# Biases of a fused attention and mixture-of-experts kernel: value bias written to PSUM by ScalarE, query and output bias as one wide product per bank

**Profiler page.** How to read it: one execution, slowest core, us unless ns; L and a number is a source line. 1 busy time by engine, 2 the same in 40 slices (tenths; PEclk the granted TensorE clock), 3 DMA queues, 4 the chain that set the end, 5 groups by cost and what they waited for, 6 DMA issues and landing times.

```text
span 1780.9 us, 30317 instructions
## 1 busy us (share of the span) xinstructions
PE 1601.2 (90%) x11005; PEld 1390.0 (78%) x11005; DVE 997.1 (56%) x3034; ACT 915.3 (51%) x1692; POOL 965.7 (54%) x730
## 2 busy tenths in 40 slices
PE   4999999877999998688998999999999999999920
PEld 4565776665556776578998999999999999999920
DVE  5453147778751468656644555555555555555547
ACT  2342355554432465565544555555555555555545
POOL 2431014866885127544353777777667677776630
PEclk8999999978999999799999999999999999999965
DMA  4233334535446245354345676776877766766567
GB/s 157 95 131 121 121 113 159 202 125 178 166 167 214 95 155 195 118 163 154 122 169 170 164 164 144 176 170 145 191 171 184 168 149 160 164 156 150 117 160 247
DMA packets 176372, 279.14 MB, mean 157 GB/s; under 512 B 38459, under 2 KB 123879, under 8 KB 170589
## 3 DMA queue, kind: packets, MB, share of 16 engines
q1 hardware_dynamic: 107088, 193.91, 33.2%
q0 software_dynamic: 63168, 73.94, 19.8%
q10 hardware_dynamic: 5968, 9.34, 2.0%
HBM read 144.47 MB, written 186.52 MB: 186 GB/s over the span
## 4 chain that ended last, share of the span: by engine, by line
PE 77%; DVE 10%; ACT 7%; DMA 2%; POOL 2%; issue 2%; ACTq 0%; POOLq 0%; SPq 0%; DVEq 0%
PE bank L1493 14%; PE bank L1491 14%; PE bank L1492 14%; PE bank L1546 6%; PE bank L1654 5%; PE bank L1586 5%; PE bank L1704 4%; PE bank L1523 3%; PE bank L1672 3%; ACT yt L953 2%; DVE st L963 2%; PE bank L1512 1%; PE bank L1691 1%; DVE x2r L1445 1%; DMA xa<-in_x 1%
## 5 line engine op out<-in xcount | busy, mean ns | idle before, releaser
L622 POOL DMA_INDIRECT y_d<-eo,sx x320 | 501.6, 1567 | 239.0 <-ACT eo L923 125.4
L1491 PE MATMUL bank<-eh,wh 128*128 128x256 f32 x1536 | 452.7, 295 | 0.0
L1493 PE MATMUL bank<-eh,wl 128*128 128x256 f32 x1536 | 437.0, 284 | 0.0
L1492 PE MATMUL bank<-el,wh 128*128 128x256 f32 x1536 | 436.8, 284 | 0.0
L494 POOL DMA_INDIRECT xe_d<-row,dsti x256 | 268.2, 1048 | 137.6 <-issue 73.3
L1492 PEld LDWEIGHTS bank<-el,wh 128*128 128x128 f32 x1536 | 297.3, 194 | 0.0
L1491 PEld LDWEIGHTS bank<-eh,wh 128*128 128x128 f32 x1536 | 297.1, 193 | 0.0
L1493 PEld LDWEIGHTS bank<-eh,wl 128*128 128x128 f32 x1536 | 296.4, 193 | 0.0
L1142 DVE TENSOR_TENSOR hf<-bank,sa 128x512 f32<-128x512 f32 x192 | 132.3, 689 | 186.6 <-ACT sa L727 186.6
L727 ACT ACTIVATE sa<-bank 128x512 f32<-128x512 f32 x192 | 114.6, 597 | 226.3 <-PE bank L1493 226.2
L1491 PE MATMUL bank<-wh,hh 128*128 128x256 f32 x768 | 218.1, 284 | 1.4 <-DVE hl L1147 1.4
(11 more groups left out here) (197 smaller groups left out, 2874.6 us busy)
## 6 DMA issues: line engine op xcount, KB each, us to landing
xg<-xe_d SPq DMA_DIRECT2D x160, 289.0 KB, 3.1
wld<-in_w SPq DMA_DIRECT2D x96, 256.0 KB
vt_d<-vt SPq DMA_DIRECT2D x16, 1024.0 KB, 4.1
vt<-vt_d SPq DMA_DIRECT2D x16, 1024.0 KB, 7.6
xa<-in_x SPq DMA_DIRECT2D x16, 512.0 KB, 4.0
xt_d<-xt SPq DMA_DIRECT2D x16, 512.0 KB, 3.9
xt<-xt_d SPq DMA_DIRECT2D x16, 512.0 KB, 5.8
xb<-in_x SPq DMA_DIRECT2D x16, 512.0 KB, 5.2
```

The source lines that it names most:

```text
L622: pool.indirect_dma_start(y_d, bass.IndirectOffsetOnAxis(ap=sx[buf][:, t, 0:1], axis=0), eo[buf][:, t, :], None, bounds_check=NT - 1, oob_ ...
L1491: nc.tensor.matmul(dst_, ah, bh, start=start, stop=False, **kw)
L1492: nc.tensor.matmul(dst_, ah, bl, start=False, stop=False, **kw)
L1493: return nc.tensor.matmul(dst_, al, bh, start=False, stop=stop, **kw)
```

**Timings so far.**

| what | value |
|---|---|
| median of 3 runs | 1783.39 us |
| profiled execution, its own time | 1782.66 us |
| its span | 1780.9 us |
| TensorE products busy | 1601.2 us, 90% |
| VectorE, ScalarE, GpSimd busy | 997.1, 915.3, 965.7 us |
| chain that ended last | TensorE 77%, VectorE 10%, ScalarE 7% |

**Reference program.**

```python
x = _ln(x, ln1_w, ln1_b)
qk = _silu(x @ Wqk.T + bqk)          # 64 columns
v = _silu(x @ Wv.T + bv)             # 512 columns
...
gate = _silu(x @ Wg.T + bg)
out = gate * (qo + lo)
out = out @ Wo.T + bo                # 256 columns
return _ln(out, ln2_w, ln2_b)
```

**Change tried.** ScalarE gets a copy of the value bias, repeated on all partitions (`vb`), and after it has read tile t of the values it copies `vb` into the same bank for the tile that comes two later. It does so for 46 of the 64 tiles (`laid`); the first two tiles of the first block and all 16 tiles of blocks 8 to 11 keep the bias product. TensorE then waits for this copy (`a_vb`) and accumulates on it. The query bias of the 4 tiles of a block is one product with 256 columns in place of four with 64; the output bias of two tiles is one product with 512 columns in place of two with 256.

```diff
+        def laid(g, t):
+            return t >= 2 if g == 0 else not NB <= g < NB + LAG
...
                 nc.scalar.activation(vt[g % 2][:, t, :], bank[t % 2][:, :], ACT.Silu).then_inc(a_v, 1)
+                ng, nt = (g, t + 2) if t < 2 else (g + 1, t - 2)
+                if ng // NB == g // NB and laid(ng, nt):
+                    act.wait_ge(a_v, g * TB + (t + 1))
+                    nc.scalar.activation(bank[t % 2][:, :], vb[:, :], ACT.Copy).then_inc(a_vb, 1)
...
             def queries(g, bk):
                 pe.wait_ge(a_xt, g + 1)
+                nc.tensor.matmul(bank[bk][:, 0:TB * QK], ones_f, qb_f[:, :, :].rearrange("p t d -> p (t d)"), start=True,
+                                 stop=False, skip_group_check=True)
                 for t in range(TB):
-                    dst_ = bank[bk][:, t * QK:(t + 1) * QK]
-                    nc.tensor.matmul(dst_, ones_f, qb_f[:, :], start=True, stop=False)
...
                         pe.wait_ge(a_v, g * TB + (t - 1))
-                    nc.tensor.matmul(bank[t % 2][:, :], ones_r[:, :], vb_r[:, :], start=True, stop=False)
+                    if laid(g, t):
+                        pe.wait_ge(a_vb, laid_to(g, t))
+                    else:
+                        nc.tensor.matmul(bank[t % 2][:, :], ones_r[:, :], vb_r[:, :], start=True, stop=False, skip_group_check=True)
...
+                nc.tensor.matmul(bank[4 + h][:, :], ones_r[:, :], ob_r[:, :, :].rearrange("p t d -> p (t d)"), start=True, stop=False,
+                                 skip_group_check=True)
                 for t in (2 * h, 2 * h + 1):
-                    dst_ = bank[4 + h][:, (t % 2) * D:(t % 2 + 1) * D]
-                    nc.tensor.matmul(dst_, ones_r[:, :], ob_r[:, :], start=True, stop=False)
```

More of the change, by code:

```diff
@@ L108, in build_program @@
         ones_r = sb("ones_r", [P, P], F32R, c1)
-        qb_f = sb("qb_f", [P, QK], F32, c1)
+        qb_f = sb("qb_f", [P, TB, QK], F32, c1)
         vb_r = sb("vb_r", [P, H], F32R, c1)
-        ob_r = sb("ob_r", [P, D], F32R, c1)
+        ob_r = sb("ob_r", [P, 2, D], F32R, c1)
+        vb = sb("vb", [P, H], F32, c1)
         ones_f = ones_r[:, :].bitcast(F32)
@@ L124, in build_program @@
         bmat = sb("bmat", [P, KD, P], F32, c0)
-        vb, vbh, vbl = sb("vb", [P, H], F32, c0), sb("vbh", [P, H], F32R, c0), sb("vbl", [P, H], F32R, c0)
+        vbh, vbl = sb("vbh", [P, H], F32R, c0), sb("vbl", [P, H], F32R, c0)
         ob, obh, obl = sb("ob", [P, D], F32, c0), sb("obh", [P, D], F32R, c0), sb("obl", [P, D], F32R, c0)
@@ L198, in build_program @@
         st_xt, ld_xt, st_vt, ld_vt = ([sem(f"{n}{i}") for i in range(2)] for n in ("st_xt", "ld_xt", "st_vt", "ld_vt"))
-        a_sd, a_xt, a_u, a_ta, a_v, a_kvd = (sem(n) for n in ("a_sd", "a_xt", "a_u", "a_ta", "a_v", "a_kvd"))
+        a_sd, a_xt, a_u, a_ta, a_v, a_vb, a_kvd = (sem(n) for n in ("a_sd", "a_xt", "a_u", "a_ta", "a_v", "a_vb", "a_kvd"))
         d_stat, d_rs, d_prod, d_head, d_tab, d_at, d_kvl = (sem(n) for n in (
@@ L276, in build_program, with laid_to @@
         LAST = NC - 1
+        def laid(g, t):
+            return t >= 2 if g == 0 else not NB <= g < NB + LAG
+        def laid_to(g, t):
+            return sum(laid(i // TB, i % TB) for i in range(g * TB + t + 1))
         def cols(m):
@@ L1040, in first_a @@
                 own.step(nc.vector.memset(ones_r[:, :].bitcast(F32), 1.0))
-                own.step(nc.vector.memset(qb_f[:, :], 0.0))
-                for z in (vb_r, ob_r, kvl):
-                    own.step(nc.vector.memset(z[:, :].bitcast(F32), 0.0))
+                own.step(nc.vector.memset(qb_f[:, :, :], 0.0))
+                for z in (vb_r[:, :], ob_r[:, :, :], kvl[:, :]):
+                    own.step(nc.vector.memset(z.bitcast(F32), 0.0))
                 dve.wait_ge(s_lq, 64)
@@ L1066, in first_a @@
                 own.wait()
-                own.step(nc.vector.tensor_copy(qb_f[0:1, :], qb[0:1, :]))
+                own.step(nc.vector.tensor_copy(qb_f[0:1, :, :], qb[0:1, :].unsqueeze(1).to_broadcast([1, TB, QK])))
                 assert own.n == SET["q"]
@@ L1102, in first_a @@
                 own.step(nc.vector.tensor_tensor(obl[:, :], ob[:, :], obh[:, :].bitcast(F32), ALU.subtract))
-                own.step(nc.vector.tensor_copy(ob_r[0:1, :], obh[0:1, :].bitcast(F32)))
+                own.step(nc.vector.tensor_copy(ob_r[0:1, :, :], obh[0:1, :].bitcast(F32).unsqueeze(1).to_broadcast([1, 2, D])))
                 own.wait()
-                own.step(nc.vector.tensor_copy(ob_r[32:33, :], obl[32:33, :].bitcast(F32)))
+                own.step(nc.vector.tensor_copy(ob_r[32:33, :, :], obl[32:33, :].bitcast(F32).unsqueeze(1).to_broadcast([1, 2, D])))
                 dve.wait_ge(s_tl, 32)
@@ L1507, in queries @@
                 pe.wait_ge(a_xt, g + 1)
+                nc.tensor.matmul(bank[bk][:, 0:TB * QK], ones_f, qb_f[:, :, :].rearrange("p t d -> p (t d)"), start=True,
+                                 stop=False, skip_group_check=True)
                 for t in range(TB):
-                    dst_ = bank[bk][:, t * QK:(t + 1) * QK]
-                    nc.tensor.matmul(dst_, ones_f, qb_f[:, :], start=True, stop=False)
                     for k in range(KD):
-                        ins = nc.tensor.matmul(dst_, xt[g % 2][:, k, t * P:(t + 1) * P], wq[:, k, :], start=False,
-                                               stop=(k == KD - 1))
+                        ins = nc.tensor.matmul(bank[bk][:, t * QK:(t + 1) * QK], xt[g % 2][:, k, t * P:(t + 1) * P], wq[:, k, :],
+                                               start=False, stop=(t == TB - 1 and k == KD - 1), skip_group_check=True)
                 ins.then_inc(p_u, 1)
@@ L1543, in values @@
                         pe.wait_ge(a_v, g * TB + (t - 1))
-                    nc.tensor.matmul(bank[t % 2][:, :], ones_r[:, :], vb_r[:, :], start=True, stop=False)
+                    if laid(g, t):
+                        pe.wait_ge(a_vb, laid_to(g, t))
+                    else:
+                        nc.tensor.matmul(bank[t % 2][:, :], ones_r[:, :], vb_r[:, :], start=True, stop=False, skip_group_check=True)
                     for k in range(KD):
                         ins = nc.tensor.matmul(bank[t % 2][:, :], xt[g % 2][:, k, t * P:(t + 1) * P], wv[:, k, :], start=False,
-                                               stop=(k == KD - 1))
+                                               stop=(k == KD - 1), skip_group_check=True)
                     ins.then_inc(p_v, 1)
@@ L1699, in wo_ @@
                     pe.wait_ge(a_yo, g * 2)
+                nc.tensor.matmul(bank[4 + h][:, :], ones_r[:, :], ob_r[:, :, :].rearrange("p t d -> p (t d)"), start=True, stop=False,
+                                 skip_group_check=True)
                 for t in (2 * h, 2 * h + 1):
-                    dst_ = bank[4 + h][:, (t % 2) * D:(t % 2 + 1) * D]
-                    nc.tensor.matmul(dst_, ones_r[:, :], ob_r[:, :], start=True, stop=False)
                     for k in range(KH):
-                        ins = nc.tensor.matmul(dst_, og[:, k, t * P:(t + 1) * P], wo[:, k, :], start=False,
-                                               stop=(k == KH - 1))
+                        ins = nc.tensor.matmul(bank[4 + h][:, (t % 2) * D:(t % 2 + 1) * D], og[:, k, t * P:(t + 1) * P], wo[:, k, :],
+                                               start=False, stop=(t % 2 == 1 and k == KH - 1), skip_group_check=True)
                 ins.then_inc(p_wo, 1)
```

**Outcome.** Run time went down by 0.9%.

The kernel after took 1766.72 us (median of 4 runs, 1765.45 to 1769.56) against 1783.74 us before (4 runs beside it). The ratio is 0.991 with a 95% interval of 0.9895 to 0.9926: 13 to 19 us less. The profiled execution has a span of 1765.1 us against 1780.9, 15.8 us less.

The account below looks back on a forecast made before the run. TensorE was taken to bound stage A. Values 10 us plus queries 5 less 1 for stalls, less a little absorbed where blocks wait for other engines, gave about 13 us: 1770 us, range 1763 to 1779.

Parts of the forecast that it names:

- The value product: Stage A: the value bias costs TensorE about 0.23 us a tile, 10 us over the 46 tiles that lose it.
- The wide query product: Query bias: 0.43 us instead of 0.89 saves 0.46 a block, 7 us over 16 blocks, about 5 where TensorE binds.
- The output bias: Output tiles: two narrow products cost 2 x 0.11 us, the 512-column product 0.23, so nothing is gained.
- The loop over Silu and copy: Value banks: loop 1.6 to 1.8 us against 1.72; tiles 2 and 3 stall up to 0.1 us, losing 0 to 2.
- The strongest way to another outcome: Value banks: copy much longer than Silu; tiles 2 and 3 stall 1 us each, 22 us over 11 blocks, near 1790.
- The gain carries to the end: Stages behind A: none is tied to absolute time, so the gain reaches the end, about 13 us.
- The queries' 5 us: Wide query bias: about 5 us from some 10 of 16 blocks, those that lie where TensorE binds.
- The stall: Stage A, tiles 2 and 3 of a block: up to 0.1 us each, loss 0 to 2 us, entered as 1.

**Why the prediction was right.**

The main cause is that TensorE, which sets the length of stage A, lost 1.38 us of products in each block: blocks follow each other after 15.80 us instead of 17.18, at full granted clock and with TensorE busy 50.00 of 50 us in both kernels. With the value bias alone a block takes 16.26 us (0.92 less), with the wide query bias alone 16.71 (0.47 less). Alone, the value bias brought the kernel to 1771.6 us and the query bias to 1778.5, from 1782.9; together they took 1766.7 from 1783.7.

- **The value product costs 0.23 us, not its recorded length.** This was read from the distance between tiles, 1.95 us, less the 1.72 us of their data products. It held: with the copies in place the tiles stand 1.73 us apart. For a reader of the profile this is the main point, since the recorded mean of that product was 744 ns (the last number but one of the line below, from the kernel before), which for 46 of them would have promised 34 us instead of 10. The Trainium skill, in "TensorE: Matmul & The Clock Gate", section "Back-to-back issue gap", gives an isolated gap of about 216 ns for 512 columns, and about 131 ns in a sustained stream. The 0.23 us of this float32r product agree with the first figure and not with the second.

```profile
L1544 PE MATMUL bank<-vb_r,ones_r 128*128 128x512 f32 x64 | 47.6, 744 | 0.0
```

- **The wide query product saves 0.46 us a block.** This was worked out from 0.89 us for the four narrow products of a block and 0.43 for the wide one. With the wide query bias alone a block was 0.47 us shorter. A float32 instruction of 64 columns took 0.11 us and one of 256 columns 0.22, so four times the columns cost only twice the time, and 8 narrow instructions became 2 wide ones.
- **The output bias gains nothing.** So it was forecast. Two tiles took 3.68 us before and after. One product of 512 columns costs what two of 256 did; merging pays only where the narrow product costs more than its columns.
- **The loop over Silu and copy just fits.** A bank is read by the Silu, gets its copy and is handed on while TensorE fills the other bank. The forecast was a loop of 1.6 to 1.8 us against the 1.72 us of the other bank's tile, with a loss of 0 to 2 us. The strongest way to another outcome was a copy that takes much longer than the Silu and stalls two tiles of a block by 1 us each; the copy took 602 ns, the Silu 597. The loss was nil: with the copies left out altogether the blocks stand 15.80 us apart as well. The loop was put a little too long, since the hand-overs are short (0.03 us from Silu to copy, 0.12 from copy to the next weights). It has about 0.27 us to spare, so it takes about 1.45 us: with each copy done twice the loop was 0.63 us longer, the third tile of a block came 0.36 us late, a block took 16.43 us and the kernel 1772.3.
- **The gain carries to the end, less a part where other engines bind.** The first gate product of the first batch comes 10.98 us earlier and the end 15.8. Between these, up to the end of the overlapped steps, five cheaper query groups count another 2.3 us; only 0.3 us arrived. In the 115 us with the overlapped steps TensorE waits for VectorE and ScalarE, 21.7 us in all before and 26.2 after, so cheaper products are met by longer waits. The waits grew by 4.5 us, more than the 2.0 us that are missing. The granted clock differs here too: from 372 to 388 us it was 0.50 in the kernel before, and 0.79 in the stretch of the kernel after that answers to it (361 to 377 us). How the 2.0 us divide between waits and clock is not shown. The largest of these waits in the kernel before (355 to 470 us; total, times, longest):

```profile
PE bank L1691 <- DVE dsti L1255: 10.8, 2, 9.0
PE bank L1502 <- ACT yo L814: 5.3, 1, 5.3
...
PE bank L1715 <- DVE hit L1210: 2.3, 2, 1.6
```

  and in the kernel after (344 to 459 us):

```profile
PE bank L1708 <- DVE dsti L1269: 9.4, 2, 8.2
PE bank L1732 <- DVE hit L1224: 5.7, 2, 2.9
PE bank L1516 <- ACT yo L828: 5.3, 1, 5.3
```

- **The last four A steps gave 3.5 us where their products count 5.1** (four blocks at 0.92 and three query groups at 0.46). Of the 1.6 us between, 1.1 are seen as waits: in the last of these steps TensorE now waits for the heads, which GpSimd and VectorE make from the queries, and it did not wait there before (the waits of the kernel after, 480 to 532 us):

```profile
PE bank L1548 <- DVE at L1048: 0.8, 1, 0.8
...
PE bank L1548 <- DVE hr L1019: 0.3, 1, 0.3
```

  The heads begin on GpSimd, which in these steps also scatters rows. Before, its last pair of head instructions waited 0.53 us for ScalarE's `u`; after, `u` is there at 505.73 + 0.38 = 506.11 us and GpSimd, still scattering, takes it up at 508.78. The timeline of GpSimd, before:

```profile
520.53 2.35 POOL L515 TENSOR_TENSOR hd<-u,gam 128x1024 f32<-128x1024 f32 x1 [0.53 <-ACT u L668]
```

  and of ScalarE and GpSimd after:

```profile
505.73 0.38 ACT L678 ACTIVATE u<-bank 128x256 f32<-128x256 f32 x1 [2.20 <-PE bank L1526]
...
507.79 0.97 POOL L504 DMA_INDIRECT xe_d<-row,dsti  x1 [0.30 <-issue]
508.78 2.36 POOL L525 TENSOR_TENSOR hd<-u,gam 128x1024 f32<-128x1024 f32 x1
```

  That GpSimd's scatters are what makes the heads late is read from the two traces; no run took them away.
- **The size.** The forecast was 10 us for the values, 5 for the queries, 1 for the stall and about 1 absorbed: 13 us, 1770 us. The time is 3 us below that. The queries' 5 us already left out six of the 16 blocks (2 us), so about 3 us were to be absorbed; 2.0 and 1.6 us were, by the two points above. The stall did not come. Some 0.7 us came from the start of stage A, where the clock rose earlier (below): the second block's values began 2.50 us earlier, and two value products and two query groups, one of them at the half clock, count about 1.8 of these. The last 1 us, after the second batch's first gate product, has no cause that these runs show: that tail took 1233.9 us in the change, 1234.9 before and 1238.2 with the query bias alone, though no edit touches what runs there but the output bias. So a difference of 1 us in it says nothing, and that the time lies 3 us below the forecast is in part luck.

**What to carry to other kernels.**

Price a product in a stream by the distance between the starts of its neighbours, with it and without it; the recorded lengths of overlapping products overstated this one three times. A bias can be laid into PSUM by another engine while another bank is in use, and here it cost nothing as long as reading the bank, laying the bias and the hand-overs (about 1.45 us) took no longer than the other bank's products (1.72 us): look at this loop, not at the engine's busy share. Merging narrow products into one wide one pays where the narrow one costs more than its columns (0.11 us for 64 columns against 0.22 for 256), and gave nothing where it did not (two of 256 against one of 512).

**What the runs showed of the hardware that was not expected.**

The start of stage A moves the time by 0.7 to 3.5 us, and not by what an edit saves. In the kernel before, TensorE had been idle for 9.3 us (waiting for VectorE's heads) and began at 37.2 us at a granted clock of 0.50, the lower of its two levels (1.2 GHz). The clock was still 0.50 in the stretch from 46 to 48 us, and the first value tile took 3.41 us instead of 1.72 (start us, us; from its timeline and its chain):

```profile
37.22 1.97 PE L1534 MATMUL bank<-cst,hr 128*128 128x128 f32 x8 [9.28 <-DVE hr L1005]
...
44.74 3.41 PE bank L1546 x4
```

In the kernel with the query bias alone the clock had risen to 1.00 (2.4 GHz) by 44 us. Stretches of both, columns as in the view of stage A; before:

```profile
44.00:46.00 2.00, 2.00 (x4) 1.11 (x5) 0.00 (x0) 0.38 (x1) 1.29 (x1) 0.50 0.00 0
46.00:48.00 2.00, 2.00 (x4) 0.73 (x3) 0.00 (x0) 0.00 (x0) 1.92 (x2) 0.50 0.00 0
```

and with the query bias alone:

```profile
44.00:46.00 2.00, 2.00 (x7) 0.95 (x5) 0.00 (x0) 0.60 (x1) 1.92 (x2) 1.00 0.00 0
```

The change shows 0.78 in the stretch from 46 to 48 us in its own trace. Against the kernel before, the values of the second block began 2.50 us earlier in the change and 4.82 us earlier with the query bias alone; the products saved up to there count 1.8 and 1.3 us, so 0.7 and 3.5 us are the clock's. Why the clock rose at different times is not shown; the query edit alone is not the reason, for the change has it too. So kernels are better compared by the distance between blocks than by the time at which a stage ends.

A copy of 128x512 float32 by ScalarE from SBUF into PSUM took 602 ns, and the Silu of the same size from PSUM to SBUF 597 ns, 5 ns apart. The Trainium skill, in "ScalarE: Activation LUTs", section "Step-by-step: what each stage is for", calls PSUM the lower-latency destination for ScalarE. These two instructions do not show that; they differ in their source and their function too, so they do not refute it either.
